# Two layers of a graph network: a residual summed from unnormalized rows, a last norm on another engine, and a new order of the steps

**Profiler page.** One profiled execution on the slowest core, in us unless ns is written; L12 is line 12 of the kernel. 1 busy time (PEld: TensorE's weight loads), 2 busy tenths in 40 slices (PEclk: granted clock), 3 DMA queues, 4 the chain that ended last, 5 costly groups with the idle time before them and its releaser, 6 DMA issues. The chain is left out here.

```text
span 4022.9 us, 50869 instructions
## 1 busy us (share of the span) xinstructions
PE 2822.4 (70%) x11374; PEld 1908.1 (47%) x11374; DVE 2913.5 (72%) x9378; ACT 2000.7 (50%) x5100; POOL 2138.4 (53%) x1733
## 2 busy tenths in 40 slices
PE   5777777777776777777756888888888885444343
PEld 3444444444444444444424766666777664222221
DVE  6999998899988989899957788777777772111111
ACT  4655655565555555555625555555555552222221
POOL 5444434344433434343403666666666666888887
PEclk8888887888878888788866666666666665555555
DMA  6522222222222222222212333233333322333333
GB/s 232 201 97 85 84 83 78 82 90 82 84 75 82 87 72 82 89 82 79 70 57 56 62 68 61 60 60 60 60 60 60 60 37 19 31 31 31 31 31 29
DMA packets 232537, 289.46 MB, mean 72 GB/s; under 512 B 119233, under 2 KB 145656, under 8 KB 229158
## 3 DMA queue, kind: packets, MB, share of 16 engines
q1 hardware_dynamic: 147078, 198.64, 16.1%
q0 software_dynamic: 81536, 62.76, 11.1%
q10 hardware_dynamic: 3744, 26.36, 1.7%
HBM read 153.61 MB, written 135.74 MB: 72 GB/s over the span
## 5 line engine op out<-in xcount | busy, mean ns | idle before, releaser
L453 POOL DMA_INDIRECT room<-in_x_dram,room x392 | 412.5, 1052 | 415.2 <-issue 281.0
L553 POOL TENSOR_TENSOR room<-room,wb_row 128x1024 f32<-128x1024 f32 x98 | 195.0, 1990 | 757.4 <-DVE room L683 757.4
L961 PE MATMUL bank<-w_c,room 128*128 128x128 f32 x3136 | 525.8, 338 | 80.9 <-DVE room L732 80.9
L961 PEld LDWEIGHTS bank<-w_c,room 128*128 128x128 f32 x3136 | 506.8, 253 | 91.3 <-issue 91.3
L948 PE MATMUL bank<-room,w_g 128*128 128x512 f32 x784 | 455.0, 709 | 65.3 <-ACT room L858 64.5
L866 ACT ACTIVATE room<-bank,z_bias 128x512 f32<-128x512 f32 x392 | 246.2, 679 | 420.4 <-PE bank L948 420.4
L936 PE MATMUL bank<-ident,room 128*128 128x128 f32 x784 | 156.6, 333 | 328.3 <-ACT room L850 328.3
L1131 POOL DMA_INDIRECT agg<-room x196 | 311.6, 1590 | 67.1 <-issue 58.9
L1519 PE MATMUL bank<-room 128*128 128x64 f32 (+1 forms) x1568 | 344.4, 392 | 0.0
L1153 POOL DMA_INDIRECT out_dram<-room x196 | 307.6, 1569 | 66.6 <-issue 58.9
L936 PEld LDWEIGHTS bank<-ident,room 128*128 128x128 f32 x784 | 104.2, 166 | 476.3 <-ACT room L850 389.0
(11 more groups left out here) (193 smaller groups left out, 6618.1 us busy)
## 6 DMA issues: line engine op xcount, KB each, us to landing
room<-in_x_pairs_dram SPq DMA_DIRECT2D x98, 512.0 KB, 4.1
out_dram<-room SPq DMA_DIRECT2D x98, 512.0 KB, 2.9
agg<-zeros ACTq DMA_DIRECT2D x25, 1024.0 KB
room<-in_dst_row_dram SPq DMA_DIRECT2D x49, 256.5 KB
room<-in_attrT_dram SPq DMA_DIRECT2D x49, 256.0 KB
xd_dram<-room SPq DMA_DIRECT2D x49, 256.0 KB, 3.1
q_dram<-room SPq DMA_DIRECT2D x49, 256.0 KB, 3.5
room<-q_dram SPq DMA_DIRECT2D x49, 256.0 KB
```

What stands on the lines that cost most here:

```text
L453: pool.indirect_dma_start(to, None, dram, bass.IndirectOffsetOnAxis(ap=index, axis=0), bounds_check=last_row, oob_is_err=False).then_inc(s ...
L961: last = pe.matmul(tiles(D_O)[:, j], d_rz[:, e * H2 + h, j * P:(j + 1) * P], w2_c[:, h], start=(h == 0), stop=(h == H2 - 1))
```

**Old kernel.**

- measured, median of 3: 4,022.55 us (4,019.82 to 4,023.67)
- profiled execution, its own time: 4,024.72 us
- span of the profile: 4,022.9 us
- VectorE (DVE) busy: 2,913.5 us, 72%
- TensorE (PE) busy: 2,822.4 us, 70%
- GpSimd (POOL) busy: 2,138.4 us, 53%
- ScalarE (ACT) busy: 2,000.7 us, 50%

**Computes.**

```python
h = maximum(layernorm(x), 0)
# attention over the edges: he = ft, zero for a node without an edge
beta = sigmoid(concat([he, h, he - h]) @ W_beta)
he = beta * h + (1 - beta) * he
out = relu((layernorm(he) * ln1_g + ln1_b) @ W_ff1) @ W_ff2
x = x + layernorm(out + he)
# second layer: messages over the edges, summed per node in agg
x = x + softplus_shifted(agg @ w_o1 + b_o1) @ w_o2 + b_o2
```

**Modification.**

- VectorE's residual was `normed rows x root + bank`, one operation for each node. It is now a plain sum of the clipped rows `d_v` and the PSUM bank, one operation for each half. For this `un` is kept at another scale: `(v - mean) * rinv + inv`, the mean over the columns and the norm's bias are folded into the weight `w1_c`, and the hidden activation has no bias.
- The last norm's scale and shift is a ScalarE activation for each node (`d_last_norm`), with its factors made by small VectorE operations; GpSimd adds `x + c` (`d_sum`). Before, VectorE did both in one operation for each node (`d_result`).
- `d_v` and the scales get four slots instead of two, `d_prod` and `d_un` one instead of two. The statistics of the clipped rows are a step of their own.
- The table is zeroed in pieces of half the width, four a step.
- The lists of all five queues have a new order and new lags.

```diff
-    ZERO_PIECE = 2048
+    ZERO_PIECE = 1024
+    PIECES = 4
...
-                walk(sp, GROUPS, [(EACH, 0, d_load), (SPARSE, 1, f_load), (SPARSE, 5, f_spill_rows), (SPARSE, 11, f_spill_q),
-                                  (EACH, 6, d_store)], (1, 2 * T), ROUND)
+                walk(sp, GROUPS, [(SPARSE, 2, f_load), (SPARSE, 12, f_spill_q), (EACH, 2, d_load), (EACH, 8, d_store),
+                                  (SPARSE, 7, f_spill_rows)], (1, 2 * T), ROUND)
...
+                def d_sum(a):
+
+                    k = a.slot(U)
+                    held(pool, pool_passed, d_yn_done[0], a.done())
+                    held(pool, pool_passed, d_yn_done[1], a.done())
+                    held(pool, pool_passed, d_xc_done, a.done())
+                    pool.tensor_tensor(d_out[:, k], d_out[:, k], d_xc[:, k].rearrange("p (j d) -> p j d", j=TD), ALU.add)\
+                        .then_inc(d_out_done, 1)
...
-                walk(pool, GROUPS, [(EACH, 2, d_base), (SPARSE, 1, f_gathers((0, 1, 2, 3))), (SPARSE, 2, f_gathers((4, 5, 6, 7))),
-                                    (EACH, 0, d_products)], (1, 5), ROUND)
+                walk(pool, GROUPS, [(EACH, 3, d_base), (EACH, 1, d_products), (SPARSE, 3, f_gathers((4, 5, 6, 7))),
+                                    (SPARSE, 2, f_gathers((0, 1, 2, 3))), (EACH, 6, d_sum)], (1, 5), ROUND)
...
+                dve.tensor_tensor(w1_c[:], bank[:, 2, 0:F], w1_g[:], ALU.add)
...
+                    dve.tensor_tensor(d_inv[:, s], d_exp1[:, s], d_rootx[:, s], ALU.mult).then_inc(d_inv_done, 1)
...
-                        after(dve, d_out_done, a.done(2))
-                        for j in range(e * T, (e + 1) * T):
-                            last = dve.scalar_tensor_tensor(node(d_y[:, s], j), d_un[:, s, j], d_root[:, a.slot(U), j:j + 1],
-                                                            tiles(D_O)[:, j - e * T], ALU.mult, ALU.add)
-                        last.then_inc(d_y_done[e], 1)
+                        after(dve, d_yn_done[e], a.done(2))
+                        dve.tensor_tensor(half_by_node(d_y[:, s], e), half_by_node(d_v[:, a.slot(U)], e),
+                                          bank[:, D_O].rearrange("p (q t d) -> p q t d", q=PAIRS // 2, t=2), ALU.add)\
+                           .then_inc(d_y_done[e], 1)
...
+                def d_spread_of_y(a):
+
+                    s = a.slot(2)
+                    dve.wait_ge(d_ybn_done, a.done())
+                    dve.tensor_tensor(d_yvar[:, s], d_scale2[:, a.slot(U)], stat(d_ybn[:, s], 2), ALU.mult).then_inc(d_yvar_done, 1)
+
+                def d_shift_of_y(a):
+
+                    s = a.slot(2)
                     dve.wait_ge(d_rstdy_done, a.done())
-                    dve.wait_ge(d_xc_done, a.done())
-                    after(dve, d_stored[k], a.landed(U))
-                    for j in range(TD):
-                        last = dve.scalar_tensor_tensor(d_out[:, k, j], node(d_y[:, s], j), d_rstdy[:, a.slot(U), j:j + 1],
-                                                        d_xc[:, k, j * D:(j + 1) * D], ALU.mult, ALU.add)
-                    last.then_inc(d_out_done, 1)
-
-                walk(dve, GROUPS, [(EACH, 5, d_result), (SPARSE, 9, f_sums), (SPARSE, 8, f_divisors), (SPARSE, 7, f_flags),
-                                   (EACH, 1, d_dots), (SPARSE, 7, f_maxima), (SPARSE, 6, f_products), (EACH, 3, d_residual(0)),
-                                   (EACH, 1, d_gates), (EACH, 0, d_stats), (EACH, 3, d_residual(1)), (EACH, 1, d_shift),
-                                   (SPARSE, 7, f_denominators), (SPARSE, 4, f_shift), (EACH, 0, d_clipped), (EACH, 3, d_stats_of_y),
-                                   (SPARSE, 3, f_stats)], (1, 5, 2 * T), ROUND)
+                    after(dve, d_yn_done[0], a.done(2))
+                    after(dve, d_yn_done[1], a.done(2))
+                    dve.tensor_tensor(d_ry[:, s], d_scale[:, a.slot(U)], d_rstdy[:, s], ALU.mult).then_inc(d_ry_done, 1)
+                    dve.wait_ge(d_ry_done, a.done())
+                    dve.scalar_tensor_tensor(d_shift_y[:, s], stat(d_ybn[:, s], 1), -1.0, d_ry[:, s], ALU.mult, ALU.mult)\
+                       .then_inc(d_shift_y_done, 1)
+
+                walk(dve, GROUPS, [(EACH, 1, d_dots), (SPARSE, 4, f_stats), (SPARSE, 7, f_flags), (SPARSE, 9, f_sums),
+                                   (SPARSE, 7, f_maxima), (EACH, 1, d_gates), (EACH, 0, d_stats), (EACH, 3, d_sums(0)),
+                                   (EACH, 1, d_shift), (EACH, 0, d_clipped), (SPARSE, 7, f_denominators), (SPARSE, 6, f_products),
+                                   (EACH, 0, d_stats_of_v), (EACH, 3, d_sums(1)), (EACH, 4, d_shift_of_y), (SPARSE, 4, f_shift),
+                                   (SPARSE, 8, f_divisors), (EACH, 3, d_stats_of_y), (EACH, 3, d_spread_of_y)], (1, 5, 2 * T), ROUND)
...
-                    act.wait_ge(d_nmt_done, a.done())
-                    after(act, d_y_done[1], a.done(2))
+                    act.wait_ge(d_shift_u_done, a.done())
+                    after(act, d_tr_done[1], a.done(1))
                     for j in range(TD):
-                        last = act.activation(d_un[:, s, j], node(d_v[:, s], j), ACT.Identity, bias=d_nmt[:, s, j:j + 1],
-                                              scale=d_t[:, s, j:j + 1])
+                        last = act.activation(d_un[:, j], node(d_v[:, a.slot(U)], j), ACT.Identity, bias=d_shift_u[:, s, j:j + 1],
+                                              scale=d_rinv[:, s, j:j + 1])
                     last.then_inc(d_un_done, 1)
...
-                            last = act.activation(d_rz[:, e * H2 + h], bank[:, D_Z + h], ACT.Relu, bias=z_bias[:, h:h + 1])
+                            last = act.activation(d_rz[:, e * H2 + h], bank[:, D_Z + h], ACT.Relu)
...
+                def d_last_norm(e):
+                    def step(a):
+                        s, k = a.slot(2), a.slot(U)
+                        act.wait_ge(d_shift_y_done, a.done())
+                        after(act, d_stored[k], a.landed(U))
+                        for j in range(e * T, (e + 1) * T):
+                            last = act.activation(d_out[:, k, j], node(d_y[:, s], j), ACT.Identity, bias=d_shift_y[:, s, j:j + 1],
+                                                  scale=d_ry[:, s, j:j + 1])
+                        last.then_inc(d_yn_done[e], 1)
+                    return step
...
-                walk(act, GROUPS, [(EACH, 0, zero_piece), (SPARSE, 6, f_keys), (EACH, 2, d_transposed(0)), (EACH, 1, d_exps),
-                                   (SPARSE, 7, f_exps), (SPARSE, 5, f_relus), (SPARSE, 4, f_roots), (EACH, 2, d_hidden(0)),
-                                   (EACH, 1, d_roots_of_u), (EACH, 2, d_transposed(1)), (EACH, 0, d_roots), (EACH, 2, d_hidden(1)),
-                                   (EACH, 1, d_normed), (SPARSE, 4, f_normed), (SPARSE, 7, f_reciprocals), (EACH, 3, d_roots_of_y)], (1,), ROUND)
+                walk(act, GROUPS, [(EACH, 0, zero_piece), (EACH, 2, d_transposed(0)), (EACH, 1, d_exps), (EACH, 5, d_last_norm(0)),
+                                   (SPARSE, 4, f_roots), (SPARSE, 7, f_exps), (EACH, 1, d_roots_of_u), (SPARSE, 8, f_reciprocals),
+                                   (SPARSE, 5, f_relus), (SPARSE, 6, f_keys), (EACH, 0, d_roots), (EACH, 2, d_hidden(0)),
+                                   (EACH, 2, d_transposed(1)), (EACH, 1, d_normed), (EACH, 2, d_hidden(1)),
+                                   (EACH, 4, d_last_norm(1)), (EACH, 3, d_roots_of_y), (SPARSE, 4, f_normed)], (1,), ROUND)
...
-                walk(pe, GROUPS, [(EACH, 2, d_transposes(0)), (EACH, 3, d_down(0)), (EACH, 2, d_up(0)), (SPARSE, 6, f_logits),
-                                  (SPARSE, 5, f_transposes), (EACH, 2, d_transposes(1)), (EACH, 3, d_down(1)), (SPARSE, 8, f_spreads),
-                                  (EACH, 2, d_up(1)), (SPARSE, 5, f_products)], (1, 5), ROUND)
+                walk(pe, GROUPS, [(SPARSE, 5, f_transposes), (EACH, 2, d_up(0)), (EACH, 2, d_transposes(1)), (EACH, 3, d_down(1)),
+                                  (EACH, 2, d_up(1)), (SPARSE, 8, f_spreads), (SPARSE, 5, f_products), (EACH, 1, d_transposes(0)),
+                                  (SPARSE, 6, f_logits), (EACH, 2, d_down(0))], (1, 5), ROUND)
```

More of the change, by code:

```diff
@@ L243, in build @@
         w1_g = sb("w1_g", [P, F])
+        w1_c = sb("w1_c", [P, F])
+        n_mean = sb("n_mean", [P, P])
+        b_mean = sb("b_mean", [P, P])
         w2_sb = sb("w2_sb", [P, H2, D])
@@ L367, in build @@
         d_x = fsb("d_x", [P, U, PAIRS * D * 2])
-        d_v = fsb("d_v", [P, 2, PAIRS * D * 2])
-        d_prod = fsb("d_prod", [P, 2, PAIRS * D * 2])
-        d_un = fsb("d_un", [P, 2, TD, D])
+        d_v = fsb("d_v", [P, U, PAIRS * D * 2])
+        d_prod = fsb("d_prod", [P, PAIRS * D * 2])
+        d_un = fsb("d_un", [P, TD, D])
         d_unT = fsb("d_unT", [P, HALVES, R])
@@ L376, in build @@
```

(74 more changed lines are left out.)

**Effect.** New time over old: 0.9947, so faster.

The changed kernel takes 4,000.54 us (median of 7, 3,985.67 to 4,008.21) where the kernel before takes 4,022.55 us (median of 7): a ratio of 0.9947, 95% interval 0.993 to 0.9963. It is 22 us faster, and 274 were forecast.

A forecast was written before the change was run, and what follows sets the result against it. VectorE, busy 549 of 600 us (91%), was taken to bound the first stage; 98 groups falling from 20.8 to 18.0 us save 274 us of 4,023, later stages untouched, giving 3,748 us, range 3,640 to 3,860.

The forecast's parts named there:

- The step that failed: First stage, GpSimd: gains one addition of 1,024 columns, 2.4 us a group, from 8.6 to 11.0 us busy.
- VectorE's saving of 3.2 us to 15.9: First stage, VectorE: result and residual operations go, smaller ones come; busy time a group falls from 19.1 to about 15.9 us.
- the 3.1 us that the forecast put down for the eight result operations: First stage, VectorE: eight result operations a group are lost, 217.4 us / 71 = 3.1 us.
- That queues in order would not reach 91%, and a group would take 18 us at 88%: First stage: with ScalarE and TensorE level with VectorE, its share drops to 88%, a group takes about 18.0 us.
- TensorE and its clock: First stage: TensorE's work stays at 15.6 us a group, at a granted clock of 0.82.
- The way to a slower kernel that the forecast named: First stage: added steps tie queues together, ScalarE delays hidden activations for TensorE; 22 us a group, 4,140 us; slower 0.04.

The follow-up runs named there:

- run 26: Not a label: 26 counts operations; "that run" is the changed kernel with GpSimd's sum replaced by a fill of zeros, 3,694.43 us in one run.

**Why the prediction was wrong: the work went, and its time came back as waiting behind GpSimd.**

The forecast was 3,748 us (3,640 to 3,860), 274 us faster, and the kernel came out at 4,000.5, 22 us faster. The direction held and the size did not.

- **Main cause.** The change gives GpSimd a third operation a group of 1,024 nodes that reads SBUF, the sum of the normed rows and `x + c`, 2.36 us long and followed by the 2.5 us of `x + c`. While either runs, VectorE's operations that read two tensors of SBUF stand still. In the changed kernel five of them are stretched: on the mean 1,572 ns instead of 168 and 360 instead of 228 for two that come in every group; 2,870 instead of 672, 2,074 instead of 170 and 1,803 instead of 170 for three that come in every second. That is 1.40 + 0.13 + 1.10 + 0.95 + 0.82 = 4.4 us a group, where the kernel before lost 0.96 us (3.06 us instead of 2.18 for its eight result operations, and 0.08 on a small one). With both GpSimd additions cut to eight elements and all else kept, the changed kernel took 3,575.5 us; with the sum alone replaced by a fill of the same tile, which reads nothing and takes 0.97 us, it took 3,694.4 us in one run.
- **The step that failed** is that GpSimd gains one addition of 2.4 us a group, from 8.6 to 11.0 us, and that this costs the kernel nothing, since GpSimd has idle time. Size and length were right (2.36 us, and 329.6 / 29 = 11.4 us a group). The price was not: VectorE's operations that end with the sum stand still for 1.40 + 0.13 + 0.95 = 2.5 us a group, and those that end with `x + c` for 1.10 + 0.82 = 1.9 us, where `x + c` had cost 0.96 us before. So the sum costs its whole length, and in the new order `x + c` costs 1 us more than it did. The kernel before with `x + c` done twice, 2.4 us more on the idle engine, took 4,275.5 us instead of 4,020.8, or 2.6 us a group, of which 2.0 are VectorE's longer busy time.
- **The books.** A group took 1,200 / 57.5 = 20.9 us before and 1,200 / 58 = 20.7 after. VectorE's own work fell from 18.0 to 15.4 us (busy 19.0 and 19.8 us, less 0.96 and 4.4), its time standing still rose by 3.4, and its idle time fell from 1.9 to 0.9: -2.6 + 3.4 - 1.0 = -0.2 us. The groups are counted to half a group, which is 0.2 us, so this shows that saving and loss nearly cancel, and no more. (From one `x + c` to the next it is 20.97 us before and 20.65 after; the profiled execution of the changed kernel is its fastest, 3,985.7 us.)
- **VectorE's saving of 3.2 us to 15.9** was near: 15.4 is what is left, and 2.6 what went. The 0.6 us between is of one kind with the failed step: the 3.1 us that the forecast put down for the eight result operations held 0.88 us of standing still, which more than covers it. Alone they take 2.2 us, as the kernel before shows with its `x + c` cut (3,948.7 us).
- **That queues in order would not reach 91%, and a group would take 18 us at 88%**, was too careful. VectorE reached 96% in the changed kernel, though 4.4 of its 19.8 us are standing still, and 95% with 16.4 us a group where both additions were cut, with ScalarE at 90% and TensorE at 87% beside it.
- **TensorE and its clock** do not explain the result: the granted clock was 0.83 from 400 to 1,600 us before and after, a mean between the levels of 1.2 and 2.4 GHz. It was 0.89 in the run with both additions cut, where TensorE was busy 87% of the time and not 73%.
- **The way to a slower kernel that the forecast named**, queues tied together through the new steps, was not what held this kernel. A tie of another kind, between VectorE and GpSimd, came about where the sum was put last in VectorE's list: GpSimd's `x + c` waited for it, the products waited behind that, VectorE waited 4.6 us a group for the products, and the kernel took 4,144.5 us with no operation stretched.
- **What to do with the sum** follows from the main cause. In the middle of VectorE's list it is 1.23 us of work there and took 3,907.3 us, 93 us better than on GpSimd, though 1.9 us a group still stood still behind `x + c` and the products.

Whether a better order could hide all three GpSimd operations under VectorE's one-input and PSUM operations was not tried.

The Trainium skill, "SBUF — State Buffer", section "Summary: rules for kernel authors", states that where a VectorE instruction has two SBUF inputs and the GpSimd one reads SBUF, the second to issue fully blocks until the first is finished. The trace agrees on the full block: in the changed kernel VectorE's operation of eight columns ended at 1,010.03 us and GpSimd's sum at 1,010.00, and GpSimd's own `x + c` grew to 2.71 us behind a two-input operation of VectorE. On who was first it does not settle it: that operation of eight columns, 0.17 us long when free, has its start on record at 1,007.06 us, 0.57 us before the sum's, and is blocked all the same, as in all 29 groups of this kind (0.55 to 0.69 us). Starts of GpSimd in a profile are rough, and no run here tells more.

**What to carry to other kernels.**

An operation moved from VectorE to an idle GpSimd is not free while VectorE has operations with two SBUF inputs: if it reads SBUF, price it at its full GpSimd length on VectorE's path, take off only what is sure to run beside one-input or PSUM-reading operations, and look again at what GpSimd's older operations meet in the new order. Before such a move look for equal operations of unequal length in the groups by form, or a mean far above the median: here the 453 ns of the result operations, which take 346 with `x + c` cut, stood in the profile of the kernel before. When one engine's busy share rises although its work fell, read the length of its smallest operations first.

**What the runs showed of the hardware that was not expected.**

- A VectorE operation on 128x8 that takes 0.17 us took 2.9 to 3.1 us in 29 groups when a GpSimd addition of 1,024 columns met it, and counts as busy for all of it.
- A GpSimd fill of 1,024 columns took 0.97 us and did not stretch two-input operations (0.17 us each under it). But a one-input operation with a constant (`tensor_scalar` on 128x8, else 0.16 us) that started under it took 0.42 us, from 1,027.78 to 1,028.20, and the fill ended at 1,028.16. In that run 26 of the 68 such operations from 400 to 1,600 us met the fill, and all 26 took 0.40 to 0.46 us and ended 0.03 us behind it. So the fill does block that form; why it does, no run shows.
- GpSimd's gather issues (1.0 us each) did not stretch the two-input operations that they met alone: on 128x8 one took 0.23 us beside an issue (L718) and another 0.17 (L722 at 1,030.24). But in the kernel before 5 of 58 one-input operations with a constant on 128x8 (L706) took 0.34 to 0.42 us instead of 0.15, and each ended 0.03 us before the end of a gather issue.
